# Attention with a feed-forward branch: the third batch's statistics, sums and half of its normalising placed earlier

### Which function is being tuned?

```python
xn = layernorm(x)                     # x: 8 batches x 1024 tokens x 256, fp32, eps 1e-5
q = xn @ wq.T + bq ; k = xn @ wk.T + bk ; v = xn @ wv.T + bv
attn = softmax(q @ k.T / 16) @ v      # per batch
W2 = W + (up_aux @ (lora_up @ (lora_down @ down_aux))).T
out = x + attn + xn @ W2 + b
```

### Which lines change?

Statistics of batch 2 (`make_stats(2)`, `make_mean_var(2)`, `make_rstd(2)`), the sums and e of batch 1, the columns and rows of batch 2's statistics and the load of its transposed x move to earlier places in their engines' lists. GpSimd calls `norm_x_t(2, 0)` ahead of `make_p_lo(1)` and `norm_x_t(2, 1)` behind it, where both stood after it before, and `make_x_bias(1)` goes behind `shift_raw(1)`. At the start, `make_first_xn(3)` goes ahead of the low half of wv, GpSimd waits for it before its first products, and the banks of the third and fourth first z are exchanged. ScalarE makes `raw(1, 1)` two instructions sooner.

```diff
--- before.py
+++ after.py
@@ -285,7 +285,7 @@
 
         TURN_BANKS = (g_ps[0], g_ps[1], g_ps[1], s_ps[3])
         FIRST_V_BANKS = (o_ps[0], g_ps[0], o_ps[0], o_ps[0])
-        FIRST_Z_BANKS = (s_ps[0], s_ps[1], o_ps[0], o_ps[1])
+        FIRST_Z_BANKS = (s_ps[0], s_ps[1], o_ps[1], o_ps[0])
         FIRST_FFN_BANKS = (o_ps[0], o_ps[1], o_ps[0], o_ps[1])
         RANK_BANK = s_ps[3]
         WARM = 24
@@ -405,10 +405,11 @@
 
             load(1)
             load(2)
+            load_t(2)
             for b in range(B):
                 for c in range(CHUNKS - (b == B - 1)):
                     store(b, c)
-                    if c == 0 and b + 2 < B:
+                    if c == 0 and 0 < b < B - 2:
                         load_t(b + 2)
                     if c == 0 and b + 3 < B:
                         load(b + 3)
@@ -544,6 +545,8 @@
             make_rstd(0, 0)
             make_rstd(0, 1)
             pool.wait_ge(e_row_made, 1)
+
+            pool.wait_ge(first_xn_made, 2)
             make_first_prod(0, 0)
             make_first_prod(0, 1)
             make_rstd(0, 2)
@@ -565,12 +568,14 @@
                 add_first_ffn(j)
             shift_raw(0)
             make_p_lo(0)
+            make_rstd(2)
             add_first_ffn(PAIRS - 1)
             pool.wait_ge(first_ffn_added, PAIRS)
+            shift_raw(1)
             make_x_bias(1)
-            shift_raw(1)
-            make_rstd(2)
+            norm_x_t(2, 0)
             make_p_lo(1)
+            norm_x_t(2, 1)
             for b in range(B):
                 if b > 0:
                     make_p_lo(CHUNKS * b)
@@ -583,11 +588,12 @@
                     make_x_bias(b + 1)
                     make_e_raw(b + 1)
                     make_p_lo(CHUNKS * b + 1)
-                if b + 2 < B:
+                if 0 < b < B - 2:
                     norm_x_t(b + 2, 0)
                 shift_raw(CHUNKS * (b + 1))
                 if b + 2 < B:
-                    norm_x_t(b + 2, 1)
+                    if b > 0:
+                        norm_x_t(b + 2, 1)
                     make_xt_lo(b + 2, 0)
                     if b + 3 < B:
                         make_rstd(b + 3)
@@ -657,11 +663,11 @@
                 nc.scalar.activation(e[b % 2][:, :], e_raw[:, :] if b >= EARLY else e_sum[:, :], ACT.Identity,
                                      bias=e_const).then_inc(e_made, 1)
 
-            def make_stat_cols(b):
+            def make_stat_cols(b, quads=range(QUADS)):
                 act.wait_ge(rstd_made, rstd_count(b))
                 act.wait_ge(minus_mean_made, rstd_count(b))
                 wait(act, stat_rows_made, 2 * (b - EARLY))
-                for r in range(QUADS):
+                for r in quads:
                     for q in range(QUADS):
                         nc.scalar.activation(stat_cols[q * BLOCK:(q + 1) * BLOCK, :, :, r],
                                              norm_stats[b % 2][r * BLOCK:(r + 1) * BLOCK, :, :], ACT.Copy)\
@@ -753,9 +759,12 @@
             make_raw(1, 0)
             make_p_hi(0, 2)
             make_p(0, 6)
+            make_raw(1, 1)
             make_p(0, 7)
             make_p_hi(0, 3)
-            make_raw(1, 1)
+            make_e_sum(1, range(TILES))
+            make_e(1)
+            make_stat_cols(2, range(QUADS - 1))
 
             for g in range(LAST):
                 b, c = divmod(g, CHUNKS)
@@ -768,7 +777,7 @@
                     make_raw(g + 1, 1)
                     make_p_hi(g, 2)
                     make_p_hi(g, 3)
-                if c == (0 if b else 1) and b + 2 < B:
+                if b > 0 and c == 0 and b + 2 < B:
                     make_stat_cols(b + 2)
                 make_p(g + 1, 0)
                 make_p(g + 1, 1)
@@ -782,13 +791,15 @@
                 if later:
                     make_xt_hi(b + 2, 0)
                 make_p(g + 1, 4)
+                if g == 0:
+                    make_stat_cols(2, range(QUADS - 1, QUADS))
                 make_groups_hi(b, c, 2)
                 for i in range(5, TILES):
                     make_p(g + 1, i)
                 if later:
                     make_xt_hi(b + 2, 1)
                 make_groups_hi(b, c, 3)
-                if c == 0 and b + 1 < B:
+                if c == 0 and 0 < b < B - 1:
                     make_e_sum(b + 1, range(TILES))
                     make_e(b + 1)
 
@@ -950,10 +961,10 @@
             make_first_xn(1)
             dve.wait_ge(e_row_mm, 1)
             nc.vector.tensor_scalar(e_row, s_ps[3][:, 0:D], SCALE, None, ALU.mult).then_inc(e_row_made, 1)
+            make_first_xn(3)
             dve.wait_ge(wv_hi_made, 1)
             nc.vector.tensor_tensor(vf_lo[:, :, 0:D], wv_t_sb, vf_hi[:, :, 0:D].bitcast(f32), ALU.subtract)\
               .then_inc(wv_lo_made, 1)
-            make_first_xn(3)
             turned_lo(0)
             dve.wait_ge(b_parts_mm, 1)
             nc.vector.tensor_scalar(b_parts[:, :], o_ps[1][:, 0:DT + 1], SCALE, None, ALU.mult)\
@@ -990,6 +1001,10 @@
             first_z_lo(3)
             for n in range(2, TILES):
                 make_tile_max(0, n)
+                if n == 5:
+                    dve.wait_ge(x_loaded[0], DMA)
+                if n in (5, 6):
+                    make_stats(2, range(n - 5, n - 4))
 
             make_max_t(0)
             make_block_max(0)
@@ -1000,6 +1015,7 @@
             dve.wait_ge(ffn_lo_made, 1)
             for i in range(HELD):
                 shift(0, i)
+            make_stats(2, range(2, 5))
             first_v_lo(3)
 
             for g in range(LAST):
@@ -1016,6 +1032,10 @@
                 make_groups_lo(b, c, 0)
                 for n in range(2, TILES):
                     make_tile_max(g + 1, n)
+                    if g == 0 and n in (4, 5, 6):
+                        make_stats(2, range(n + 1, n + 2))
+                    if g == 0 and n == 6:
+                        make_mean_var(2)
                 make_max_t(g + 1)
                 make_block_max(g + 1)
                 make_max_col(g + 1)
@@ -1039,9 +1059,6 @@
                 make_groups_lo(b, c, 1)
                 if g == 0:
                     make_out(b, c * QT + 1)
-                if g == 1:
-                    make_stat_row(2, 0)
-                    make_stat_row(2, 1)
                 if c == 1 and b + 3 < B:
                     dve.wait_ge(x_loaded[(b + 3) % 2], DMA * ((b + 4) // 2))
                     make_stats(b + 3, range(TILES // 2))
@@ -1057,9 +1074,8 @@
                 make_groups_lo(b, c, 2)
                 if g == 0:
                     nc.vector.tensor_reduce(e_row_sum[:, :], e_row, AXIS, ALU.add).then_inc(e_row_sum_made, 1)
-                    dve.wait_ge(x_loaded[0], DMA)
-                    make_stats(2, range(TILES))
-                    make_mean_var(2)
+                    make_stat_row(2, 0)
+                    make_stat_row(2, 1)
             for t in range(TILES - QT, TILES):
                 make_out(B - 1, t)
 
@@ -1122,9 +1138,9 @@
                     pe.wait_ge(a_lo_made, 1)
                 pe.wait_ge(turned_lo_made, PAIRS // 2 * (h + 1))
                 if k == 2:
+                    pe.wait_ge(ffn_summed, 1)
+                elif k == 3:
                     pe.wait_ge(first_v_lo_made, 3)
-                elif k == 3:
-                    pe.wait_ge(ffn_summed, 1)
                 z(FIRST_Z_BANKS[k], 0, h, d).then_inc(first_z_mm, 1)
 
             def group(b, k, shifts=0):
```

### What did one profiled run look like?

One profiled execution on the slowest core, in us unless ns is written; L12 is line 12 of the kernel. 1 busy time (PEld: TensorE's weight loads), 2 busy tenths in 40 slices (PEclk: granted clock), 3 DMA queues, 4 the chain that ended last, 5 costly groups with the idle time before them and its releaser, 6 DMA issues.

```text
span 519.7 us, 8246 instructions
## 1 busy us (share of the span) xinstructions
PE 507.3 (98%) x3016; PEld 451.7 (87%) x3016; DVE 364.6 (70%) x825; ACT 276.6 (53%) x588; POOL 377.6 (73%) x228
## 2 busy tenths in 40 slices
PE   7999999968999999999999999999999999999997
PEld 7789888957989899898988989898898989889897
DVE  5768776946668765795848858687666848476594
ACT  3668467255482657547472674816565461735450
POOL 4768927199949968799669987699697976671730
PEclk9999999979999999999999999999999999999999
DMA  8020014000050100501032010501003010100102
GB/s 253 25 81 3 1 48 156 1 40 1 1 203 1 42 0 9 196 1 42 1 104 100 1 41 1 202 2 42 0 1 121 2 41 1 42 0 2 42 0 82
DMA packets 7681, 25.08 MB, mean 48 GB/s; under 512 B 836, under 2 KB 2778, under 8 KB 6746
## 3 DMA queue, kind: packets, MB, share of 16 engines
q1 hardware_dynamic: 7498, 24.54, 13.0%
q10 hardware_dynamic: 144, 0.03, 0.0%
HBM read 16.17 MB, written 8.39 MB: 47 GB/s over the span
## 4 chain that ended last, share of the span: by engine, by line
PE 87%; POOL 6%; DVE 3%; ACT 2%; DMA 1%; issue 1%; POOLq 0%; DVEq 0%
PE o_ps L1200 11%; PE o_ps L1199 10%; PE o_ps L1198 10%; PE g_ps L1070 9%; PE g_ps L1071 9%; PE g_ps L1072 9%; PE s_ps L1070 8%; PE s_ps L1072 8%; PE s_ps L1071 8%; POOL p_lo L532 2%; POOL x_t L518 2%; ACT s L693 1%; POOL xt_lo L524 1%; DMA small<-in_small 1%; PE o_ps L1070 1%
## 5 line engine op out<-in xcount | busy, mean ns | idle before, releaser
L532 POOL TENSOR_TENSOR p_lo<-s,p_hi 128x1024 fp32r<-128x1024 f32 x60 | 143.8, 2429 | 32.2 <-ACT p_hi L700 32.1
L693 ACT ACTIVATE s<-s,e 128x512 f32<-128x512 f32 x128 | 84.1, 713 | 119.0 <-DVE s L922 119.0
L1198 PE MATMUL o_ps<-v_hi,p_hi 128*128 128x258 f32 x480 | 134.9, 281 | 2.1 <-POOL p_lo L532 2.1
L1200 PE MATMUL o_ps<-v_lo,p_hi 128*128 128x256 f32 x480 | 136.1, 283 | 0.0
L1199 PE MATMUL o_ps<-v_hi,p_lo 128*128 128x258 f32 x480 | 135.2, 282 | 0.0
L1198 PEld LDWEIGHTS o_ps<-v_hi,p_hi 128*128 128x128 f32 x480 | 91.3, 190 | 4.2 <-POOL p_lo L532 2.5
L1199 PEld LDWEIGHTS o_ps<-v_hi,p_lo 128*128 128x128 f32 x480 | 91.1, 190 | 1.6
L1200 PEld LDWEIGHTS o_ps<-v_lo,p_hi 128*128 128x128 f32 x480 | 90.2, 188 | 0.0
L881 DVE SCALAR_TENSOR_TENSOR tile_max<-s_ps,e,tile_max 128x512 f32<-128x512 f32 x80 | 59.9, 749 | 35.1 <-PE s_ps L1072 33.4
L1070 PE MATMUL s_ps<-xt_hi,zt_hi 128*128 128x512 f32 x192 | 75.1, 391 | 0.3 <-ACT raw L684 0.3
L1071 PE MATMUL s_ps<-xt_lo,zt_hi 128*128 128x512 f32 x192 | 74.8, 389 | 0.0
(11 more groups left out here) (167 smaller groups left out, 1004.1 us busy)
## 6 DMA issues: line engine op xcount, KB each, us to landing
out<-base SPq DMA_DIRECT2D x15, 512.0 KB, 2.7
x_sb<-in_L_attn_x SPq DMA_DIRECT2D x7, 1024.0 KB, 8.2
x_t<-in_x_t SPq DMA_DIRECT2D x6, 1024.0 KB, 6.2
x_sb<-in_L_attn_x SPq DMA_DIRECT2D x4, 256.0 KB, 5.2
out<-base SPq DMA_DIRECT2D x4, 128.0 KB, 1.9
s<-in_L_attn_wk SPq DMA_DIRECT2D x1, 256.0 KB, 4.5
s<-in_L_attn_wq SPq DMA_DIRECT2D x1, 256.0 KB, 5.0
s<-in_L_attn_wv SPq DMA_DIRECT2D x1, 256.0 KB, 5.2
```

What stands on the lines that cost most here:

```text
L532: nc.gpsimd.tensor_tensor(p_pair(g, p_lo_sb, j), s_pair(j), p_pair(g, p_hi_sb, j).bitcast(f32), ALU.subtract).then_inc(p_lo_made, 1)
L693: nc.scalar.activation(s[:, n, :], s[:, n, :], ACT.Exp, bias=e[b % 2][:, n:n + 1]).then_inc(p_made, 1)
L1198: nc.tensor.matmul(o[:, 0:D + ONES], hi, v_hi[i][:, n, 0:D + ONES], start=first, stop=False)
L1200: mm = nc.tensor.matmul(o[:, 0:D], hi, v_lo[i][:, n, :], start=False, stop=last)
```

### What were the times without the change?

| | before |
|---|---|
| median of 3 runs | 523.61 us (521.95 to 523.65) |
| the profiled execution | 521.79 us, span 519.7 us |
| TensorE busy | 507.3 us (98%) |
| GpSimd busy | 377.6 us (73%) |
| VectorE busy | 364.6 us (70%) |
| ScalarE busy | 276.6 us (53%) |
| mean granted TensorE clock | 0.993 |
| granted clock, 108 to 114 us | 0.50 |

### What happened to the run time?

Run time went down by 2.2%.

| | before | after |
|---|---|---|
| median | 522.78 us (4 runs, 521.94 to 523.65) | 511.15 us (4 runs, 510.93 to 511.33) |
| ratio | | 0.9777 (95% interval 0.9755 to 0.980) |
| profiled execution | 521.79 us, span 519.7 us | 511.33 us, span 509.5 us |
| TensorE busy | 507.3 us (98%) | 504.6 us (99%) |
| mean granted clock | 0.993 | 1.000 |

The times of the kernel before form two groups with nothing between them, 521.8 to 522.7 us and 523.2 to 524.3 us (31 executions in three sets); the execution that was profiled, of 521.79 us, belongs to the lower one.

A forecast was written before the change was run, and what follows sets the result against it. The prediction took TensorE, busy for 98% of the span, to bound the kernel. It summed 523.6 - 8.6 (third batch) - 0.5 (start) = 514.5 us, then predicted 514.3 us, range 511.8 to 517.2.

The forecast's parts named there:

- The claim that nothing but order changes: Whole kernel: nothing added or taken away; batch 2's statistics, columns, rows and load come up to 25 us sooner, in idle time.
- The sum of 8.6 us: Third batch: 3.9 + 2.6 + 2.1 us on the path to the end, all to go with the change.
- the three terms: TensorE's 3.91 us stop until 109.33, half clock behind it, low halves of p 2.1 us late; all from batch 2's delayed normalising.
- The step from the split to the copies of v: ScalarE waits for normalising before splitting x transposed, so its copies of v come late and TensorE stands for 3.91 us.
- The gain at the start: A token tile normalised ahead of a weight's low half brings TensorE's second turn forward by an estimated half microsecond.
- The risk of normalising ahead of the low halves of p: Second chunk: 4.86 us of normalising stand ahead of p's low halves; TensorE wants the last pair near 88 us, margin about one microsecond.
- the forecast's way to the other side: Statistics' rows late: normalising stops TensorE 4.9 us, half clock costs 2.6, ScalarE delays; about 524 us; chance of slower 0.02.

### Why the forecast named the right stretch and still lay above the time

**The main cause is one chain on GpSimd.** The engine could not begin to normalise batch 2 before VectorE had made the rows of its statistics, and behind the normalising it had the low half of x transposed, the next batch's reciprocal deviations and four low halves of p to make, which TensorE needs. Before the change the chain began at 101.66 us and let TensorE go on at 130.17; with the change it begins at 72.80 and is done at 118.3, ahead of TensorE's use at 120.14. With the changed kernel's normalising put back in GpSimd's old order it took 510.93 us; with the two rows besides at their old place on VectorE 520.95 us. These 10.0 us are the price of the rows' place alone, all else being early in both. As a median it hides two groups of runs: the lower one of the late-row kernel is 9.2 us slower than 510.93, the upper one 10.9. The kernel before has two such groups as well (medians 522.13 and 523.63 us beside these runs), and set group against group it is 1.8 to 2.0 us slower than the late-row kernel; that is what the remaining edits give, and it agrees with the 1.65 to 1.87 us measured for those at the start alone. That the groups of the two kernels are of one kind is not shown.

**The claim that nothing but order changes and that the loss in the third batch goes: right.** TensorE's two chunks that took 37.10 and 33.10 us take 30.45 each, and the granted clock stays at 1.00.

**The sum of 8.6 us, from a stop of 3.9, 2.6 us of half clock and 2.1 us of late low halves as terms: this step failed by its size.** The chunks' distances give 9.3 us in the same trace: the rows of waits leave out what lies in issue and in first matmuls behind a wait, 2.65 us for the low halves where 2.1 was read. On the chip the late rows cost 10.0 us in the median. And the 8.6 us were read in an execution of 521.79 us, of the lower group, but taken off a median of 523.61, of the upper group, where the late rows cost 10.9.

**That the three terms hang on one delay: right, and more so than the sum says.** When, with rows late, ScalarE's split was moved behind the copies of v, so that most of the first stop vanished, the time was not 5.7 us lower but 522.60, 1.65 us higher: TensorE took up the last pair of low halves at 129.18 us, as at 129.19 with the stop. The three terms were one delay seen at three places; what sets it is when the chain on GpSimd ends, and the early stop with its half clock only used up time that TensorE would have waited there.

**The step from the split to the copies of v: right.** ScalarE stood 7.91 us before its split at 106.55, with v's copies behind it in its list, while their matmuls had been done. Its timeline in the kernel before:

```profile
106.55 1.06 ACT L676 ACTIVATE xt_hi<-x_t 128x1024 fp32r<-128x1024 f32 x1 [7.91 <-POOL x_t L518]
...
108.12 0.64 ACT L639 ACTIVATE v_hi<-g_ps 128x256 fp32r<-128x256 f32 x2
```

The Trainium skill says in "PSUM — Partial Sum Buffer", section "Engine vs sequencer instructions", that the queues of ScalarE, VectorE and GpSimd are strictly first in, first out. The trace agrees: with the rows late and the split placed behind the copies in the list, the copies came at once (the second at 101.64 us, the split at 105.60), and TensorE's stop near 105 us shrank from 3.91 to 0.66 us.

**The gain at the start, forecast as half a microsecond: mis-sized.** With those edits undone the kernel took 512.80 us, 1.65 us more than 511.15. The forecast saw the second turn of x on TensorE alone, and gave it 0.5 us; by the trace it was worth 0.8. It did not price the exchange of two banks (0.4 us: TensorE no longer holds the third z until the low half of v is out of its bank; with the edits undone VectorE has taken that out at 26.55 us and the third z begins at 26.70) nor the second raw tile copied two instructions sooner (0.6 us less before the first p times v, 0.3 us of it lost again behind it). The trace adds these to 1.5 us, and the two profiled executions (512.89 and 511.33) differ by 1.56: all of it reaches the end.

**The risk of normalising ahead of the low halves of p: harmless, and the order needless.** The second chunk's low halves ended at 87.22 us, 2.5 us before TensorE's last pair of that chunk at 89.7 (87.55 and 2.14 us more, the distance from first to last pair), where the forecast saw about one microsecond. With both steps of normalising behind them the time is the same within 0.3 us. Nor did the statistics' rows come late, as the forecast's way to the other side had it: VectorE began them at 70.29 us, GpSimd normalised from 72.80, and TensorE had no wait there.

**The starting point, and the miss in sum.** The forecast's terms give 523.6 - 8.6 - 0.5 = 514.5 us, 3.36 us above the measured time; that it then said 514.3 has no reason in its text. Of the 3.36 us, seen from the profiled executions, 1.8 is the start from 523.61 in place of the 521.79 us of the execution in which the terms were read, 0.7 is the loss (9.3 for 8.6), and 0.4 the start of the kernel (0.86 us at the second chunk for 0.5); the other half microsecond lies between spans and times and between single runs and medians. The direction and the stretch were read rightly.

### What carries over to other kernels?

Take a sum's terms and the time that they are taken off from the same execution: here one execution was profiled, the median came from another group of runs, and more than half of the miss lay in that.

When the limiting engine waits several times within one stretch, follow the last of these waits back first: if one chain on another engine ends there, the earlier waits, and a half clock between them, are not costs to be added up. Price such a loss by how far apart the limiting engine's blocks are, against an undisturbed pair of blocks, and not by the table of waits. To cure it, move the chain's beginning (here two calls on VectorE, with the statistics, columns and sums that they need ahead of them); the order behind that is free as long as each use is met.

### What did the hardware show that was not expected?

**A small VectorE instruction was held for as long as a GpSimd product ran.** In the kernel before, one tile of 128x256 normalised on VectorE took 1.35 us from 9.61 us on, beside GpSimd's product from 9.10 (1.71 us); the same instruction takes 0.41 us in the changed kernel, where GpSimd waits for it. With the edits at the start undone it took 1.35 us again, from 10.12 us on beside a product from 9.60. The Trainium skill ("SBUF — State Buffer", section "Who interferes with whom") says that VectorE in a mode that uses both ports and GpSimd exclude each other for a whole instruction. The trace agrees with that in its times: the instruction ended at 10.96 us, behind the product's 10.81. That it runs in such a mode no run shows; alone it takes 0.41 us, as long as a tensor-tensor operation of the same shape.

**The same stop cost unequal amounts of clock.** Two kernels stopped TensorE for 3.91 us near 105 us. In the kernel before, the twelve matmuls behind it took 5.28 us; in the one with the two rows of the statistics made late, and GpSimd's old order, 4.44 (from 108.34 to 112.78), against 2.72 at the full 2.4 GHz. By stretches of 2 us (us, TensorE busy (x), granted clock, DMA share, GB/s), the clock in the kernel before falls to its lower level (1.2 GHz, 0.50) while TensorE still stands:

```profile
106.00:108.00 2.00, 0.00 (x0) 0.94 0.00 0
108.00:110.00 2.00, 0.67 (x2) 0.50 0.00 0
```

In the kernel with late rows it is at its upper level all through the stop and falls when the matmuls are back:

```profile
106.00:108.00 2.00, 0.00 (x0) 1.00 0.00 0
108.00:110.00 2.00, 1.66 (x5) 0.70 0.00 0
110.00:112.00 2.00, 2.00 (x7) 0.50 0.64 262
112.00:114.00 2.00, 2.00 (x10) 0.95 0.00 0
```

The kernel with late rows has times from 519.97 to 520.33 and from 521.58 to 522.00, with nothing between. Its profile, of an execution of 522.00 us, shows a second stretch of half clock behind the late low halves (0.82, 0.50 and 0.83 from 128 to 134 us), and from the last pair to the next chunk it takes 29.96 us. The profile of the kernel before, of 521.79 us, near the lower end of its runs, has full clock there and takes 28.44. That this second stretch makes the step between the groups fits (1.52 us in the traces, 1.7 in the times of the late-row runs), but no profile of a lower one of the late-row runs was taken, so it stays open.
